# First attention: the softmax weights stay unnormalised until the value product has left PSUM

### What is the reference?

```python
h = _layernorm(x) * (1 + ca) + sa                 # x: (16, 512, 128)
q, k, v = h @ WQ, K @ WK, V @ WV                  # 16 heads of 64; K and V are the same for the 16 images
scores = where(causal, q @ k.T * 64 ** -0.5, -inf)
x = x + ga * (softmax(scores) @ v).reshape(...) @ WO
h = _layernorm(x) * (1 + cb) + sb
x = x + gb * ffn(h)                               # gb: one row of 128 for each image
...                                               # the second layer follows
```

### Which lines change?

PN is transposed and multiplied with V as it comes from the exponential. GpSimd spreads 1/sum of a pair's rows over 64 columns for each head (RB), TensorE transposes that as a sixth unit (R), ACT copies it to RS, and DVE multiplies O by RS while it copies it to OT. Unit 4 is now copied by DVE. The transposes wait for the exponentials instead of the two multiplications. To make room in SBUF, the rows of the gate gb (gbB) are no longer filled by `modulation` but in a block of their own behind the attention.

```diff
@@ -83,9 +83,9 @@
         maskN = sb(ctx, "maskN", [P, P], BF16)
         maskT = sb(ctx, "maskT", [P, P], BF16)
         half = sb(ctx, "half", [P, NT])
-        ones1 = sb(ctx, "ones1", [1, P])
+        one = sb(ctx, "one", [P, 1])
         modT = sb(ctx, "modT", [P, 5, B])
-        gbB = sb(ctx, "gbB", [P, B, D])
+        gb0 = sb(ctx, "gb0", [B, D])
         bn = sb(ctx, "bn", [P, NT, 6])
         mv = sb(ctx, "mv", [P, NT, 2])
         rstd = sb(ctx, "rstd", [P, NT])
@@ -123,7 +123,7 @@
                     ch = Chain(pool, s_chain, links)
                     if first:
                         pool.memset(half[:, :], -0.5)
-                        pool.memset(ones1[:, :], 1.0)
+                        pool.memset(one[:, :], 1.0)
                         pool.memset(ident[:, :], 0.0)
                         pool.memset(maskN[:, :], 0.0)
                         pool.memset(maskT[:, :], 0.0)
@@ -207,7 +207,7 @@
                                                         start=True, stop=True)
                             last.then_inc(s_bc, 1)
 
-        modulation("m0", I["c0"], I["wmod0"], True, [(GB, gbB)])
+        modulation("m0", I["c0"], I["wmod0"], True, [], gb0)
 
 
         NORM_LINKS = 2
@@ -322,6 +322,8 @@
             rec = sb(mem, "rec", [P, 4, NT])
             PN = sb(mem, "PN", [P, 4, SWID])
             PT = sb(mem, "PT", [P, 2, 2, SWID])
+            RS = sb(mem, "RS", [P, 2, S])
+            RB = sb(mem, "RB", [P, 2, NT, P])
             OT = sb(mem, "OT", [P, NP0, S])
             gcol = sb(mem, "gcol", [P, 1])
             AT = OT[:, NP0 - 1, :]
@@ -332,14 +334,15 @@
             UNITS = [[(0, i, 0) for i in range(NT)], [(0, 1, 1), (0, 2, 1), (0, 3, 1), (0, 3, 3)],
                      [(1, i, 0) for i in range(NT)], [(1, 1, 1), (1, 2, 1), (1, 3, 1), (1, 3, 3)],
                      [(0, 2, 2), (0, 3, 2), (1, 2, 2), (1, 3, 2)]]
-            ON_ACT = (1, 3, 4)
-            NU, NA, ND = len(UNITS), len(ON_ACT), len(UNITS) - len(ON_ACT)
-
-
-
-            (s_chain, s_var, s_rstd, s_norm, s_xt, s_h, s_hh, s_hl, s_qp, s_qh, s_ql, s_s, s_mx, s_e, s_rc, s_pn, s_pp, s_t, s_ta, s_td, s_o,
+            ON_ACT = (1, 3, 5)
+            R = len(UNITS)
+            NU, NA, ND = R + 1, len(ON_ACT), R + 1 - len(ON_ACT)
+
+
+
+            (s_chain, s_var, s_rstd, s_norm, s_xt, s_h, s_hh, s_hl, s_qp, s_qh, s_ql, s_s, s_mx, s_e, s_rc, s_rb, s_t, s_ta, s_td, s_o,
              s_oc, s_y, s_at, s_ax, s_x, s_gate) = (sem(f"a0_{n}") for n in (
-                 "chain", "var", "rstd", "norm", "xt", "h", "hh", "hl", "qp", "qh", "ql", "s", "mx", "e", "rc", "pn", "pp", "t", "ta", "td",
+                 "chain", "var", "rstd", "norm", "xt", "h", "hh", "hl", "qp", "qh", "ql", "s", "mx", "e", "rc", "rb", "t", "ta", "td",
                  "o", "oc", "y", "at", "ax", "x", "gate"))
             SRING, TBANK, O, MISC = 4, 4, bank[6], bank[7]
             Y_STEP, X_STEP, XT_STEP = 5, 7, H0 - 3
@@ -353,6 +356,8 @@
                     eng.wait_ge(s_td, (b * NP0 + p) * ND + [v for v in range(NU) if v not in ON_ACT].index(u) + 1)
 
             def unit_target(p, u):
+                if u == R:
+                    return RS[:, p % 2, :]
                 if u == 4:
                     return PT[:, p % 2, :, SCOL[2]:SWID]
                 return PT[:, p % 2, u // 2, (u % 2) * S:(u % 2 + 1) * S]
@@ -423,11 +428,13 @@
                     def divide(b, h):
                         dve.wait_ge(s_e, (b * H0 + h + 1) * 3)
                         nc.vector.reciprocal(rec[:, h % 4, :], rsum[:, h % 4, :]).then_inc(s_rc, 1)
-                        dve.wait_ge(s_rc, b * H0 + h + 1)
-                        for i in (0, 1, 2):
-                            pn = PN[:, h % 4, PCOL[i]:PCOL[i] + (i + 1) * P]
-                            last = nc.vector.tensor_scalar(pn, pn, rec[:, h % 4, i:i + 1], None, ALU.mult)
-                        last.then_inc(s_pn, 1)
+
+                    def weigh(b, p, first):
+                        dve.wait_ge(s_o, b * NP0 + p + 1)
+                        unit_taken(dve, b, p, R)
+                        if p == 0 and not first:
+                            dve.wait_ge(s_y, b)
+                        nc.vector.tensor_tensor(OT[:, p % NP0, :], O, RS[:, p % 2, :], ALU.mult).then_inc(s_oc, 1)
 
                     def take(b, p, u, first):
                         dve.wait_ge(s_t, (b * NP0 + p) * NU + u + 1)
@@ -448,6 +455,11 @@
                             queries_low(b, p + 1)
                         if nxt is not None and h == XT_STEP + 2:
                             queries_low(nxt, 0)
+                        if not odd:
+                            if due(p - 3, first):
+                                weigh(b, p - 3, first)
+                            if due(p - 2, first):
+                                take(b, p - 2, 4, first)
                         if h <= H0 and not (first and h == 0):
                             divide(b, h - 1)
                         if due(p - 1, first):
@@ -479,8 +491,12 @@
                     def step(pool, b, h, first, nxt):
                         if h < H0:
                             pool.wait_ge(s_rc, b * H0 + h + 1)
-                            pn = PN[:, h % 4, PCOL[3]:PCOL[3] + S]
-                            pool.tensor_tensor(pn, pn, rec[:, h % 4, 3:4].broadcast_to([P, S]), ALU.mult).then_inc(s_pp, 1)
+                            if not (first and h < 4):
+                                pool.wait_ge(s_t, (b * NP0 + h // 2 - 1) * NU)
+                            hh = h % 2
+                            wide = rec[:, h % 4, :].unsqueeze(2).broadcast_to([P, NT, HD0])
+                            pool.tensor_tensor(RB[:, (h // 2) % 2, :, hh * HD0:(hh + 1) * HD0], wide, one[:, :].unsqueeze(2).broadcast_to([P, NT, HD0]),
+                                               ALU.mult).then_inc(s_rb, 1)
                         if nxt is not None and h == XT_STEP - 6:
                             norm_pool(pool, s_var, s_rstd, nxt + 1)
 
@@ -514,7 +530,11 @@
 
                     def take(b, p, u, first):
                         act.wait_ge(s_t, (b * NP0 + p) * NU + u + 1)
-                        buffer_free(act, b, p, first)
+                        if u == R:
+                            if not (first and p < 2):
+                                act.wait_ge(s_oc, b * NP0 + p - 1)
+                        else:
+                            buffer_free(act, b, p, first)
                         act.activation(unit_target(p, u), unit_source(p, u), ACT.Copy).then_inc(s_ta, 1)
 
                     def begin(act):
@@ -525,12 +545,7 @@
                         p, odd = divmod(h, 2)
                         if not odd:
                             if due(p - 2, first):
-                                take(b, p - 2, 4, first)
-                            if due(p - 3, first):
-                                act.wait_ge(s_o, b * NP0 + p - 2)
-                                if p == 3 and not first:
-                                    act.wait_ge(s_y, b)
-                                act.activation(OT[:, (p - 3) % NP0, :], O, ACT.Copy).then_inc(s_oc, 1)
+                                take(b, p - 2, R, first)
                         if h < H0:
                             exps(b, h, first)
                         if due(p - 1, first):
@@ -577,11 +592,18 @@
 
                     def transposes(b, p, us, first):
                         for u in us:
-                            pe.wait_ge(s_pn, b * H0 + 2 * p + (1 if u < 2 else 2))
-                            pe.wait_ge(s_pp, b * H0 + 2 * p + (1 if u < 2 else 2))
+                            if u == R:
+                                pe.wait_ge(s_rb, b * H0 + 2 * p + 2)
+                            else:
+                                pe.wait_ge(s_e, (b * H0 + 2 * p + (1 if u < 2 else 2)) * 3)
                             n = p * NU + u - 2
                             if not (first and n < 0):
                                 unit_taken(pe, b, n // NU, n % NU)
+                            if u == R:
+                                for i in range(NT):
+                                    last = nc.tensor.transpose(unit_bank(p, u)[:, i * P:(i + 1) * P], RB[:, p % 2, i, :], ident[:, :])
+                                last.then_inc(s_t, 1)
+                                continue
                             for m, (hh, i, j) in enumerate(UNITS[u]):
                                 c = PCOL[i] + j * P
                                 last = nc.tensor.transpose(unit_bank(p, u)[:, m * P:(m + 1) * P],
@@ -592,7 +614,7 @@
 
                         if not (first and p == 0):
                             pe.wait_ge(s_oc, b * NP0 + p)
-                        for u in (2, 4):
+                        for u in (3, 4):
                             unit_taken(pe, b, p, u)
                         for j, c in KEYS:
                             for hh in range(2):
@@ -611,7 +633,7 @@
                         if h < H0:
```

(23 more changed lines are left out.)

### What does the profiler show before the change?

The page is one execution under the profiler, slowest core; times in us unless marked ns, Lnnn a source line. Parts: engine busy times, 40 slices in busy tenths (PEclk is TensorE's granted clock), DMA queues, the critical chain, the costliest instruction groups (busy, mean ns, idle before and its releaser), DMA issues. The chain is left out here.

```text
span 3957.5 us, 77979 instructions
## 1 busy us (share of the span) xinstructions
PE 3192.0 (81%) x24014; PEld 2463.0 (62%) x24016; DVE 2712.1 (69%) x6557; ACT 2106.7 (53%) x5144; POOL 1734.3 (44%) x1915
## 2 busy tenths in 40 slices
PE   6999999999999996499991688888888886566763
PEld 3666666666666655389990476777676775566663
DVE  5999999998999984943335487877777786522121
ACT  3666666666666762045550466666676664222221
POOL 1121211111211111167770466666676675138886
PEclk9999999999999995799995799999899998568886
DMA  2000000000000001111113000000000000403332
GB/s 79 1 0 0 0 0 0 0 0 0 0 0 0 0 1 46 53 38 47 47 47 92 7 2 2 2 2 2 2 2 2 2 2 1 133 20 42 42 42 28
DMA packets 93953, 77.84 MB, mean 20 GB/s; under 512 B 19856, under 2 KB 85648, under 8 KB 93088
## 3 DMA queue, kind: packets, MB, share of 16 engines
q0 software_dynamic: 31520, 34.77, 4.6%
q1 hardware_dynamic: 53744, 35.79, 3.1%
q10 hardware_dynamic: 8448, 4.20, 0.4%
HBM read 44.76 MB, written 29.95 MB: 19 GB/s over the span
## 5 line engine op out<-in xcount | busy, mean ns | idle before, releaser
L483 POOL TENSOR_TENSOR PN<-PN,rec 128x512 f32<-128x512 f32 x256 | 266.3, 1040 | 1131.8 <-DVE rec L425 1131.8
L1500 DVE TENSOR_SCALAR PT<-duo 128x384 int32<-128x384 int32 (+1 forms) x768 | 413.9, 594 | 222.7 <-PE duo L1689 215.9
L510 ACT ACTIVATE PN<-duo,nmax 128x512 f32<-128x512 f32 (+3 forms) x1024 | 526.3, 533 | 16.5 <-DVE nmax L418 14.0
L418 DVE TENSOR_REDUCE nmax<-duo 128x1 f32<-128x512 f32 (+3 forms) x1024 | 430.4, 480 | 86.5 <-PE duo L573 85.4
L429 DVE TENSOR_SCALAR PN<-PN,rec 128x128 f32<-128x128 f32 (+2 forms) x768 | 450.0, 638 | 9.0
L1577 ACT ACTIVATE PT<-PT 128x384 f32<-128x384 f32 (+1 forms) x768 | 374.2, 558 | 143.7 <-DVE PT L1500 143.7
L587 PE MATMUL duo<-ident,PN 128*128 128x128 f32 x2560 | 354.5, 277 | 96.7 <-DVE PT L435 61.6
L571 PE MATMUL duo<-KH,QS 128*128 128x256 f32 (+2 forms) x1024 | 413.5, 405 | 4.1 <-DVE QS L408 4.0
L518 ACT ACTIVATE PT<-duo 128x512 f32<-128x512 f32 x384 | 234.5, 611 | 324.2 <-PE duo L587 324.2
L587 PEld LDWEIGHTS duo<-ident,PN 128*128 128x128 f32 x2560 | 273.1, 141 | 142.1 <-ACT PT L518 55.6
L1398 POOL TENSOR_TENSOR PT<-PT,Dg 128x256 f32<-128x256 f32 x256 | 196.2, 767 | 325.4 <-ACT PT L1577 324.8
(11 more groups left out here) (357 smaller groups left out, 8077.8 us busy)
## 6 DMA issues: line engine op xcount, KB each, us to landing
rows<-hn_h SPq DMA_DIRECT2D x32, 256.0 KB, 2.3
W<-in_w SPq DMA_DIRECT2D x3, 1792.0 KB, 12.6
hg<-rows,idx POOLq DMA_INDIRECT x264, 2.5
X<-in_x SPq DMA_DIRECT2D x16, 256.0 KB, 5.3
yg<-ffn SPq DMA_DIRECT2D x16, 256.0 KB, 3.5
yg<-ffn ACTq DMA_DIRECT2D x16, 256.0 KB, 3.8
Y<-in_w SPq DMA_DIRECT2D x2, 2048.0 KB, 10.0
out<-X SPq DMA_DIRECT2D x16, 256.0 KB, 4.2
```

The source lines that it names most:

```text
L418: ins = nc.vector.reduce_max(nmax[:, h % 2, i:i + 1], bank[(3 * h + k) % SRING][:, c:c + (i + 1) * P], AX, negate=True)
L483: pool.tensor_tensor(pn, pn, rec[:, h % 4, 3:4].broadcast_to([P, S]), ALU.mult).then_inc(s_pp, 1)
L510: ins = act.activation(PN[:, h % 4, pc:pc + (i + 1) * P], bank[(3 * h + k) % SRING][:, c:c + (i + 1) * P], ACT.Exp, bias=nmax[:, h % 2, i: ...
L1500: nc.vector.tensor_scalar(PT[:, h % PRING, c:c + w].bitcast(I32), bank[(3 * h + k) % SRING][:, m:m + w].bitcast(I32), 0x7FFFFFFF, None, AL ...
```

### How fast was the old version?

| | |
|---|---|
| measured time, median of 3 | 3963.31 us (3960.41 to 3963.72) |
| span of the profiled execution | 3957.5 us |
| mean granted TensorE clock, whole span | 0.899 |
| from 700 to 800 us, in the first attention: TensorE (PE) busy | 93.06 us |
| the same 100 us: DVE busy | 92.49 us |
| the same 100 us: ACT busy | 68.27 us |
| the same 100 us: GpSimd busy | 20.72 us |
| the same 100 us: granted clock | 1.00 |

### What was predicted before the run?

DVE bound the attention before; afterwards TensorE would wait for DVE to empty unit 4's bank. A pair of 9.21 + 0.53 + 1.3 = 11.04 us gave about +150 us over 128 pairs, gate rows perhaps 5: 4112 us, range 4045 to 4165.

### What happened to the run time?

The kernel now needs 2.6% more time.

The changed kernel takes 4064.39 us (4062.87 to 4067.79, four runs) beside 3961.86 us for the kernel before: ratio 1.0262, 95% interval 1.0249 to 1.0275, 102.5 us slower. The forecast was slower, 4112 us, range 4045 to 4165.

The account below looks back on a forecast made before the run.

Parts of the forecast that it names:

- DVE bound the attention, with TensorE close behind: Mid-attention before the change: DVE busy 92.49 us of 100, TensorE 93.06; the change takes about 2.1 us a pair off DVE.
- four more transposes: TensorE's added work in each pair of heads: eight transposes took 1.06 us, so four add about 0.53 us.
- unit 0 stalls about 1.3 us: Unit 0 reuses unit 4's bank, which DVE empties about 2.3 us after the scores: TensorE newly stalls about 1.3 us.
- The forecast pair: Time of a pair of heads after the change: 9.21 + 0.53 + 1.3 = 11.04 us, 1.2 us more.
- TensorE's own work: TensorE's work in a pair before the change: 9.82 us less 0.61 us idle ahead of its transposes, about 9.21 us.
- The sum counted 128 equal pairs: Whole attention: 1.2 us more a pair over 128 pairs, about +150 us.
- the gate rows cost perhaps 5 us: Gate rows, now in a block of their own: perhaps 5 us, an estimate without a row.
- The rival: Unit 4's bank is emptied early, TensorE never waits there, pair 9.74 us, seams tighten, about 3940 us; faster by over 0.2%: 0.11.

### Why the direction was right and the size half as large again as measured

The forecast was 4112 us, 150 us above the kernel before (3961.86 us); the changed kernel takes 4064.39 us, 102.5 us above it (ratio 1.0262, 1.0249 to 1.0275).

**The main cause, as shown.** The kernel is slower because DVE copies the transposed unit 4 out of PSUM only after it has multiplied O by RS, and TensorE's unit 0 waits for that bank. With those two DVE instructions swapped, and nothing else changed, the kernel took 3973.18 us instead of 4064.39 us, 91.2 us less; the kernel before takes 3961.9 us. The wait ahead of unit 0 went from 1.03 to 0.43 us, and the pair of heads from 10.57 to 9.97 us, which is 77 us over 128 pairs. The rest is about what TensorE's clock gives back, which fell after the longest of these waits, at the seams between images, and no longer does (last section).

**That DVE bound the attention, with TensorE close behind: right.** With the multiplications by 1/sum left out and nothing in their place, the kernel took 3862.84 us, 98.6 us less, and the pair fell from 9.82 to 9.33 us. TensorE's idle time ahead of its transposes for DVE's copies, 61.6 us before, was gone, and TensorE was busy 97.66 us of 100. So the removal was worth something, and what was put in its place gave it all back and as much again.

**That four more transposes, 0.53 us a pair, add to TensorE's pair: not in this order.** They are there as work, 76.8 us busy over 128 pairs, but without them the wait only grows by as much. With three of the four left out, the kernel took 4065.13 us, no less; 41.9 us less work was met by 41.6 us more waiting. The even step's time was set by DVE's list: last maxima, product, copy.

**That unit 0 stalls about 1.3 us: right in mechanism, too large.** The forecast laid maxima, product, copy and handovers end to end, 2.3 us after the scores. The trace shows 1.9 us (717.1 to 719.01): the maxima take about 0.6 us of it where 0.7 were forecast, and the copy starts 0.60 us behind the start of a product of 0.68 us. The wait is 1.03 us. The Trainium skill, page "TensorE: Matmul & The Clock Gate", section "Architectural detail: the array is 16× 32×32, not 1× 128×128", calls the queues of ACT and DVE strictly first in, first out. By that rule a copy whose input is ready stays behind a product that stands ahead of it, and the trace agrees: unit 4 lay ready from about 717.5 us, the product started at 717.67 us, and the copy at 718.27 us.

**The size: two terms of the pair were too large.** The forecast pair was 11.04 us, the measured one 10.57 us. Of the 0.47 us between, 0.27 us is the stall, 1.03 us instead of 1.3. The other 0.20 us is TensorE's own work, 10.57 - 1.03 - 0.53 = 9.01 us instead of 9.21. The forecast had 9.21 us as 9.82 us less the idle time that the records show, 0.36 + 0.25 us, but a break costs more than its idle time. Where TensorE does not wait, the transposes start 0.17 us before the last score matmul ends (716.93 against 717.1 us), and a break takes that overlap away as well. The kernel before has two such breaks a pair, the others have one. Their pairs, less the waits and 0.13 us for each added transpose, come out alike: 9.01 us for the changed kernel, 9.97 - 0.43 - 0.53 = 9.01 with product and copy swapped, 10.57 - 1.36 - 0.13 = 9.08 with one added transpose, 9.33 - 0.25 = 9.08 with the multiplications left out. That the lost overlap is the whole 0.2 us is an estimate from these rows; no run shows it apart. So the pair grew by 0.75 us and not by 1.2, 96 us over 128 pairs instead of about 150. The forecast of 4112 us is also some 10 us below its own terms: 3963.31 + 1.2 x 128 + 5 is 4122 us.

**The sum counted 128 equal pairs, nothing for the seams between images and nothing for the clock: off, in two ways that partly cancel.** ACT makes one gate-scaled copy for each image; from one to the next:

| kernel | pair, us | eight pairs | image, us | granted clock, 700 to 800 us |
|---|---|---|---|---|
| before | 9.82 | 78.6 | 88.37 | 1.00 |
| changed | 10.57 | 84.6 | 95.1 in 11 of 14, 93.6 in 3 | 0.98 |
| changed, copy before product | 9.97 | 79.8 | 88.8 | 1.00 |
| before, multiplications left out | 9.33 | 74.6 | 82.33 | 1.00 |

In 11 of 14 cases an image grew by 6.7 us: eight pairs by 6.0 us, the rest of the image, its seam, shrank by 0.8 us, and 1.5 us came from the clock. At the seam DVE waits for hTh and makes hTl before its maxima, so the same chain ends later. Timeline of the changed kernel, then its granted clock in the stretches around (busy of PE, PEld, DVE, ACT, POOL, then clock, DMA share, GB/s):

```profile
702.68 0.63 ACT L510 ACTIVATE hTh<-hT 128x512 fp32r<-128x512 f32 x1
...
703.35 0.69 DVE L407 TENSOR_TENSOR hTl<-hT,hTh 128x512 fp32r<-128x512 f32 x1 [2.26 <-ACT hTh L510]
...
703.86 0.60 PE L604 MATMUL duo<-ident,RB 128*128 128x128 f32 x4
703.96 1.68 DVE L423 TENSOR_REDUCE nmax<-duo 128x1 f32<-128x512 f32 x4
...
705.55 0.68 DVE L437 TENSOR_TENSOR OT<-duo,RS 128x512 f32<-128x512 f32 x1
...
706.15 0.68 DVE L442 COPY PT<-duo 128x512 f32<-128x512 f32 x1
...
706.89 1.09 PE L609 MATMUL duo<-ident,PN 128*128 128x128 f32 x8 [2.43 <-DVE PT L442]
...
707.74 0.49 PE L574 MATMUL duo<-hTh,WQh 128*128 128x512 f32 x1
...
708.05 0.60 PE L575 MATMUL duo<-hTh,WQl 128*128 128x512 f32 x1
```

```profile
705.00:707.00 2.00, 0.11 (x1) 0.12 (x2) 1.92 (x6) 2.00 (x9) 0.01 (x1) 1.00 0.00 0
707.00:708.00 1.00, 1.00 (x9) 1.00 (x10) 0.42 (x1) 0.13 (x2) 0.61 (x1) 1.00 0.00 0
708.00:710.00 2.00, 2.00 (x7) 1.24 (x7) 0.27 (x1) 1.37 (x3) 0.00 (x0) 0.52 0.00 0
710.00:711.50 1.50, 1.50 (x8) 1.10 (x7) 1.21 (x2) 1.09 (x3) 0.00 (x0) 0.51 0.00 0
711.50:713.00 1.50, 1.50 (x14) 1.27 (x15) 1.00 (x4) 1.08 (x6) 0.00 (x0) 1.00 0.00 0
```

TensorE waits 2.43 us, and one microsecond after it resumes the granted clock is about one half (1.2 GHz of 2.4) for some 3.5 us: the query matmul L575 takes 0.60 us there, and 0.40 us in the pair at 720 us. With copy and product swapped the wait at this place was 1.83 us, no fall is seen, and all images take 88.8 us. The 6.3 us an image that the swap gave are thus 8 x 0.60 = 4.8 us of pairs and 1.5 us of clock.

**That the gate rows cost perhaps 5 us: near, and by luck.** The forecast had no row for it, and no run had this part alone. ACT's last gate-scaled copy and the next stage's first instruction, before and then after:

```profile
1491.26 0.69 ACT L548 ACTIVATE OT<-duo,gcol 128x512 f32<-128x512 f32 x1 [7.22 <-PE duo L639]
1524.67 0.78 ACT L753 ACTIVATE hT_h<-duo,mod_h 128x512 f32<-128x512 f32 x1 [32.72 <-PE duo L782]
```

```profile
1582.68 0.69 ACT L563 ACTIVATE OT<-duo,gcol 128x512 f32<-128x512 f32 x1 [10.16 <-PE duo L661]
1587.91 0.60 ACT L692 ACTIVATE gbB<-duo 128x512 f32<-128x512 f32 x1 [4.54 <-PE duo L683]
...
1593.03 0.60 ACT L692 ACTIVATE gbB<-duo 128x512 f32<-128x512 f32 x1 [1.11 <-PE duo L683]
1624.77 0.78 ACT L796 ACTIVATE hT_h<-duo,mod_h 128x512 f32<-128x512 f32 x1 [31.14 <-PE duo L825]
```

The gap grew from 33.41 to 42.09 us, by 8.7 us; with copy and product swapped it is 40.02 us, 6.6 us more than before. What the start of the kernel saves, where these rows are no longer made, is not told from the noise: the attention's first hTh stands at 65.1 us in the kernel before and at 61.6 us in the changed one, but at 63.2 us with the multiplications left out (rows still made at the start) and at 63.4 us with the swap (rows moved). The net cost lies somewhere between 5 and 9 us. It is part of the 11.8 us that are left between the kernel with the swap and the kernel before; the attention is another: from its first gate-scaled copy to its last it takes 1311.8 us there and 1304.3 us before.

**The rival, that TensorE never waits there and about 3940 us come out, did not happen.** Even with the copy ahead of the product TensorE waits 0.43 us there, a pair takes 9.97 us, still 0.15 us more than before, and the kernel 3973.18 us.

### What carries over to other kernels?

When work moves off the binding engine, the new limit may lie in the order of its list and not in its load: ask of each buffer that a second engine waits for which instructions stand ahead of the one that empties it. Here an engine busy 68% of the time held up one busy 90%, and two swapped lines were worth 91 us. Leave a suspected cost out before blaming it: work that fills a wait costs nothing until the wait is gone. And count the seams as well as the steady state; here they held 2 of the 6 us an image that the removal alone gained.

### What did the runs show of the hardware that was not expected?

In a stage that keeps TensorE over 89% busy, a single wait of 2.42 to 2.52 us once an image was followed by a fall of the granted clock to about one half at 11 of 15 seams of the changed kernel; at the other four, after the same wait, it stayed at 1.00. With three of the four added transposes left out the wait was 2.75 to 2.84 us, and the clock fell again at 11 of 15. With copy and product swapped the wait at that place was 1.83 to 1.92 us, and the clock stayed at 1.00 at all 15. Each fall in the changed kernel cost about 1.5 us (95.1 against 93.6 us an image). Why four were spared was not found out. Nor was it shown that the wait alone counts: around it TensorE did nothing but transposes, so that from the last score matmul to the first query matmul 4.16 us went by in the changed kernel (703.58 to 707.74 us) and 3.56 us with the swap. The page "TensorE: Matmul & The Clock Gate" of the Trainium skill, section "HAM oscillation — how this bites in real kernels", tells of kernels whose waits bring the clock down to the lower level, and the trace agrees that waits in a busy loop can do so.
